# First attention: projected queries and keys, 64x64 score tiles, the mask inside the relative-score table, relative scores started three tiles ahead

### What is the reference?

```
kv = concat(memory, layer_input)           # 128 keys
q = (layer_input @ Wq).reshape(b, q_len, n_head, d_head)
k = (kv @ Wk).reshape(b, kl, n_head, d_head)
v = (kv @ Wv).reshape(b, kl, n_head, d_head)
r = (pe @ Wr).reshape(kl, n_head, d_head)
ac = einsum('bqhd,bkhd->bhqk', q + content_bias, k)
bd = rel_shift(einsum('bqhd,khd->bhqk', q + position_bias, r))
scores = (ac + bd) * (1.0 / np.sqrt(d_head))
scores = where(slf_attn_mask, -1e9, scores)
ctx = einsum('bhqk,bkhd->bqhd', softmax(scores), v)
out = layer_norm(layer_input + ctx @ Wo)
```

### What was edited?

- Setup keeps r (rT) and the weights Wq and Wk (split in hi and lo parts) instead of the tables QK and QR; the difference of the two biases goes through r into the table of relative biases.
- Each tile projects q (8 fp32 matmuls of 128 columns) and k (8 blocks, each three fp32r products of 256 columns). Two heads share a block, one in each 64 rows of the array.
- Relative scores: 16 fp32 matmuls with 64 rows (q by r). Content scores: 32 fp32 matmuls on 64x64 tiles of the array, for both heads of a pair and both batches; the products of the two row halves go to different PSUM banks.
- The matmul that put the mask into PSUM is gone. GpSimd adds mask x constant to the bias table for each tile (128x2064 elements), and the relative scores are added to that.
- One step holds the back half of tile n, the scores and softmax of n+1, the reading back of n+2 and the projections and relative scores of n+3. The scratch has two buffers; the loop is unrolled by four tiles.

```diff
+def walk_ahead(e, units, step):
+
+    def alone(n):
+        step(n // 4, n % 4, lambda d: 0 <= n + d < units)
+
+    for n in range(-3, 4):
+        alone(n)
+    with e.Fori(1, units // 4 - 1) as k:
+        for u in range(4):
+            step(k, u, lambda d: True)
+    for n in range(units - 4, units):
+        alone(n)
...
@@ SyncE @@
+            def step(k, u, has):
+                n = 4 * k + u
+                if has(2):
+                    t, v = n + 2, u % 2
+                    wait_alone(e, sem("l0_rel_written"), 32 * t + 32)
+                    wait_alone(e, sem("l0_rows_done"), 4 * t)
+                    for b in range(2):
+                        e.dma_start(rel_shifted[S * b:S * b + S],
+                                    scratch[v, b][:, S:S + S * KL].rearrange("h (q k) -> q h k", q=S))\
+                            .then_inc(sem("l0_rel_read"), 16)
+                if has(0) and has(4):
+                    wait_alone(e, sem("l0_pkv_done"), 4 * n + 4)
+                    load_tokens(u, n + 4)
+                if has(3):
+                    t, v = n + 3, (u + 1) % 2
+                    wait_alone(e, sem("l0_rel_pad"), t + 1)
+                    wait_alone(e, sem("l0_rel_kept"), 4 * t + 4)
+                    wait_alone(e, sem("l0_rel_read"), 32 * (t - 1))
+                    for b in range(2):
+                        e.dma_start(scratch[v, b].rearrange("h (q c) -> q h c", q=S), rel_sb[S * b:S * b + S])\
+                            .then_inc(sem("l0_rel_written"), 16)
+            walk_ahead(e, NT, step)
...
@@ GpSimd @@
+            def step(k, u, has):
+                n = 4 * k + u
+                piece = 2 * k + u // 2
+                if has(0) and u % 2 == 0:
+                    fetch_expert(piece)
+                if has(3):
+                    t, v = n + 3, (u + 3) % 4
+                    wait_alone(e, sem("l0_kv_loaded"), 48 * 4 if isinstance(t, int) and t < 4 else 48 * t + 48)
+                    wait_alone(e, sem("l0_rel_kept"), 4 * t)
+                    e.tensor_scalar(mask_f, mask8[:, v], MASKED, None, ALU.mult).then_inc(sem("l0_bias_masked"), 1)
+                    wait_alone(e, sem("l0_bias_masked"), 2 * t + 1)
+                    e.tensor_tensor(masked_bias, rel_bias[:, :, :], mask_f.unsqueeze(1).to_broadcast([P, H, KL + 1]), ALU.add)\
+                        .then_inc(sem("l0_bias_masked"), 1)
+                    wait_alone(e, sem("l0_bias_masked"), 2 * t + 2)
+                    wait_alone(e, sem("l0_rel_written"), 32 * t)
+                    e.tensor_copy(rel_sb[:, :, 0:1], masked_bias[:, :, 0:1]).then_inc(sem("l0_rel_pad"), 1)
+                if has(0):
+                    if u % 2 == 0:
+                        split_expert(piece)
+                    else:
+                        store_expert(piece)
                     x_inv_std_pool(e, "l0", n + 1, n, 1)
...
@@ TensorE, setup @@
+            e.wait_ge(sem("l0_gap_wide"), 1)
+            for g in range(4):
+                o = bank()
+                r = slice(DK * (g % 2), DK * (g % 2) + DK)
+                if g == 0:
+                    e.wait_ge(sem("l0_table_drained"), 2)
+                for i in range(4):
+                    ch = 4 * (g // 2) + i
+                    ins = e.matmul(o[:, i * P:(i + 1) * P], gap_wide[r, ch], rT[r, ch], start=True, stop=True)
+                ins.then_inc(sem("l0_table_done"), 1)
+            e.wait_ge(sem("l0_vo_loaded"), 32)
+            for g in range(4):
+                o = bank()
+                for i in range(4):
+                    h = head_at(4 * g + i)
+                    ins = e.matmul(o[:, i * P:(i + 1) * P], wvT[:, h], wo0[:, h], start=True, stop=True)
+                ins.then_inc(sem("l0_table_done"), 1)
+            e.wait_ge(sem("bases"), 1)
...
@@ TensorE, tiles @@
+            def step(k, u, has):
+                n = 4 * k + u
+                v1, v3 = (u + 1) % 2, (u + 3) % 2
+
+                if has(0):
                     for g in range(4):
+                        if has(2):
+                            e.wait_ge(sem("l0_k_kept"), 4 * (n + 2) + g + 1)
+                        elif g == 3:
+                            e.wait_ge(sem("l0_out_added"), n)
+                        else:
+                            e.wait_ge(sem("l0_pkvT_kept"), 4 * n)
+                        e.wait_ge(sem("l0_probs_ready"), 4 * n + g + 1)
                         for i in range(4):
+                            ins = e.transpose(PS[:, g, i * P:i * P + P], probs[:, 4 * g + i], ident[:, :])
+                        ins.then_inc(sem("l0_probsT_done"), 1)
+                if has(1):
+                    t = n + 1
+                    e.wait_ge(sem("l0_q_kept"), 2 * t + 2)
+                    wait_alone(e, sem("l0_k_kept"), 4 * t + 4)
+                    for ch in range(H // 2):
+                        i = ch % 4
+                        for hh in range(2):
+                            g, r = 2 * (ch // 4) + hh, slice(DK * hh, DK * hh + DK)
+                            if i == 0:
+                                if has(2):
+                                    wait_alone(e, sem("l0_rel_kept"), 4 * (n + 2) + g + 1)
+                                else:
+                                    wait_alone(e, sem("l0_rows_done"), 4 * n + g + 1)
+                            for b in range(2):
+                                ins = e.matmul(PS[S * b:S * b + S, 4 + g, i * KL:i * KL + KL],
+                                               q0T[r, v1, ch, S * b:S * b + S], k0T[r, v1, ch, KL * b:KL * b + KL],
+                                               start=True, stop=True, skip_group_check=True)
+                            if i == 3:
+                                ins.then_inc(sem("l0_scores_done"), 1)
+                if has(3):
+                    t = n + 3
+                    e.wait_ge(sem("l0_kv_loaded"), 48 * 4 if isinstance(t, int) and t < 4 else 48 * t + 48)
+                    if has(0):
+                        e.wait_ge(sem("l0_probsT_kept"), 4 * n + 1)
+                    elif has(2):
+                        e.wait_ge(sem("l0_k_kept"), 4 * (n + 2) + 1)
+                    for b in range(2):
+                        ins = e.transpose(PS[:, 0, b * KL:b * KL + KL], kv_in[:, (u + 3) % 4, b], ident[:, :])
+                    ins.then_inc(sem("l0_kvT_done"), 1)
+                if has(0):
+                    for j in range(4):
+                        G, b = j // 2, j % 2
+                        e.wait_ge(sem("l0_probsT_kept"), 4 * n + max(2 * G + 2, min(j + 2, 4)))
+                        if j == 3 and has(3):
+                            e.wait_ge(sem("l0_kv_kept"), 2 * (n + 3) + 2)
+                        e.matmul(PS[:, (j + 1) % 4], kv_in[:, u, b], probsT[:, 8 * G:8 * G + 8, S * b:S * b + S],
+                                 start=True, stop=True).then_inc(sem("l0_pkv_done"), 1)
+                if has(3):
+                    t = n + 3
+                    e.wait_ge(sem("l0_kv_kept"), 2 * t + 1)
+                    for half in range(2):
+                        if has(0):
+                            e.wait_ge(sem("l0_pkvT_kept"), 4 * n + half + 1)
+                        elif has(2):
+                            e.wait_ge(sem("l0_k_kept"), 4 * (n + 2) + half + 2)
                         for i in range(4):
+                            ch = 4 * half + i
+                            ins = e.matmul(PS[:, 1 + half, i * P:i * P + P], w_q0[:, P * ch:P * ch + P], x_own,
+                                           start=True, stop=True)
+                        ins.then_inc(sem("l0_q_done"), 1)
+                if has(0):
+                    for j in range(H):
+                        if j % 8 == 0:
+                            e.wait_ge(sem("l0_pkvT_kept"), 4 * n + (3 if j == 0 else 4))
+                        ins = e.matmul(PS[:, 3, 0:D], pkvT[:, j], VO[:, j], start=(j == 0), stop=(j == H - 1))
+                    ins.then_inc(sem("l0_out_done"), 1)
+                if has(3):
+                    t = n + 3
+                    for half in range(2):
+                        e.wait_ge(sem("l0_q_kept"), 2 * t + half + 1)
                         for i in range(4):
+                            ch = 4 * half + i
+                            for hh in range(2):
+                                g, r = 2 * half + hh, slice(DK * hh, DK * hh + DK)
+                                if i == 0:
+                                    if has(1):
+                                        e.wait_ge(sem("l0_rows_done"), 4 * (n + 1) + g + 1)
+                                    elif has(2):
+                                        e.wait_ge(sem("l0_rel_kept"), 4 * (n + 2) + g + 1)
+                                ins = e.matmul(PS[:, 4 + g, i * KL:i * KL + KL], q0T[r, v3, ch], rT[r, ch],
+                                               start=True, stop=True, skip_group_check=True)
+                                if i == 3:
```

(131 more changed lines are left out.)

363 lines of the change are left out of this document (72 added, 291 removed).

### Where does the old version spend its time?

One profiled execution on the slowest core, in us unless ns is written; L12 is line 12 of the kernel. 1 busy time (PEld: TensorE's weight loads), 2 busy tenths in 40 slices (PEclk: granted clock), 3 DMA queues, 4 the chain that ended last, 5 costly groups with the idle time before them and its releaser, 6 DMA issues. The chain is left out here.

```text
span 2361.0 us, 53547 instructions
## 1 busy us (share of the span) xinstructions
PE 1858.5 (79%) x15946; PEld 1394.0 (59%) x15946; DVE 1403.0 (59%) x4243; ACT 1143.5 (48%) x3419; POOL 852.5 (36%) x1414
## 2 busy tenths in 40 slices
PE   8898998998999877799789977538997886225993
PEld 7666666766767656566566656215665664224772
DVE  3455555545545546487667764786774785224874
ACT  0455455445445543355456643216774774003772
POOL 0112112111112214355456653343442443443774
PEclk6899999999999998899899989668996997556997
DMA  6544444554454530222100000000000000004775
GB/s 167 106 95 108 106 97 96 113 107 97 108 107 90 117 69 0 104 91 92 60 14 16 16 6 0 0 0 1 0 0 11 12 11 10 27 27 129 224 216 168
DMA packets 214228, 166.54 MB, mean 71 GB/s; under 512 B 27216, under 2 KB 188368, under 8 KB 213776
## 3 DMA queue, kind: packets, MB, share of 16 engines
q1 hardware_dynamic: 205584, 142.84, 24.6%
q0 software_dynamic: 8576, 22.88, 2.8%
HBM read 91.92 MB, written 73.76 MB: 70 GB/s over the span
## 5 line engine op out<-in xcount | busy, mean ns | idle before, releaser
L241 POOL TENSOR_SCALAR sb_next_var_eps<-sb_next_moments 128x1 f32<-128x1 f32 (+1 forms) x184 | 43.2, 235 | 697.0 <-DVE sb_next_moments L236 695.8
L634 DVE CUSTOM_DVE_ANT_0 sb_probs<-PS,sb_work 128x128 f32<-128x128 f32 x512 | 113.3, 287 | 303.2 <-DMA sb_work<-rel_scratch 302.1
L788 POOL TENSOR_TENSOR sb_work<-sb_work,sb_cols 128x512 f32<-128x512 f32 x128 | 134.1, 1048 | 318.4 <-ACT sb_work L995 203.4
L682 ACT ACTIVATE sb_probs<-sb_probs,sb_work 128x128 f32<-128x128 f32 x512 | 197.8, 388 | 100.0 <-DVE sb_work L640 100.0
L926 DVE TENSOR_REDUCE sb_work<-PS 128x8 f32<-128x512 f32 x256 | 175.5, 686 | 87.1 <-PE PS L831 85.9
L674 ACT ACTIVATE sb_work<-PS 128x512 f32<-128x512 f32 x128 | 76.4, 597 | 291.5 <-PE PS L532 291.5
L502 PE MATMUL PS<-sb_work,sb_tables 128*128 128x128 f32 x1024 | 143.8, 298 | 64.1 <-ACT sb_work L664 64.1
L809 PE MATMUL PS<-sb_ident,sb_work 128*128 128x128 f32 x1024 | 168.3, 289 | 32.5 <-ACT sb_work L962 27.6
L962 ACT ACTIVATE sb_work<-sb_work 128x512 f32<-128x512 f32 x256 | 161.3, 630 | 59.9 <-DVE sb_work L928 59.2
L928 DVE TENSOR_TENSOR sb_work<-PS,sb_work 128x512 f32<-128x512 f32 x256 | 177.1, 692 | 8.8
L502 PEld LDWEIGHTS PS<-sb_work,sb_tables 128*128 128x128 f32 x1024 | 134.8, 206 | 74.2 <-ACT sb_work L664 70.2
(11 more groups left out here) (272 smaller groups left out, 4357.4 us busy)
## 6 DMA issues: line engine op xcount, KB each, us to landing
rel_scratch<-sb_work SPq DMA_DIRECT2D x64, 516.0 KB, 6.5
sb_work<-rel_scratch SPq DMA_DIRECT2D x64, 512.0 KB, 6.5
expert_rows<-sb_blank SPq DMA_DIRECT2D x36, 520.0 KB, 2.8
sb_w_up<-expert_halves SPq DMA_DIRECT2D x23, 512.0 KB
sb_w_down<-expert_halves SPq DMA_DIRECT2D x23, 512.0 KB
expert_halves<-sb_e_halves POOLq DMA_DIRECT2D x16, 512.0 KB, 8.2
sb_work<-expert_rows SPq DMA_DIRECT2D x23, 260.0 KB
sb_e_raw<-e_W POOLq DMA_DIRECT2D x16, 256.0 KB, 3.0
```

Source lines behind the costliest of these rows:

```text
L682: ins = e.activation(probs[:, v, b, hp], probs[:, v, b, hp], ACT.Exp, bias=neg_max[:, v, b, hp:hp + 1], scale=SCALE0, accum_out=row_sum[:, ...
L788: e.tensor_tensor(k_masked[:, u], k_sb[:, u].rearrange("p (b k) -> p b k", b=2).unsqueeze(2) .to_broadcast([P, 2, 4, S]), col("place").uns ...
```

### How fast was the old version?

| | |
|---|---|
| median of 3 runs | 2361.67 us |
| profiled execution, time / span | 2362.87 / 2361.0 us |
| busy share PE, DVE, ACT, POOL | 79%, 59%, 48%, 36% |
| mean granted TensorE clock | 0.885 |
| 300 to 600 us (first attention): PE, DVE, ACT, POOL busy | 269.8, 163.1, 152.5, 55.7 us |
| the same stretch: granted clock, DMA share | 0.97, 0.47 |
| table products of the setup (L438 to L454) | 6.5 to 45.3 us |
| first transposes of probabilities | 82.2 us |

### What was predicted before the run?

The round-trip loop was taken to bound the tile, with TensorE's work close behind. TensorE's 3.8 us less work and most of 2.5 us idle give 19 us a tile, 190 us less; setup and filling offset: 2175 us, between 2115 and 2265.

### Did it help?

New time over old: 0.9455, so faster.

The changed kernel took 2231.12 us (median of 4 runs, 2229.37 to 2236.13) against 2359.39 us for the kernel before: a ratio of 0.9455, 95% interval 0.9424 to 0.9487. It is 128 us faster; the profiled executions have spans of 2227.8 and 2361.0 us, 133 us apart.

A forecast was written before the change was run, and what follows sets the result against it.

The forecast's parts named there:

- taking that loop away pays only as far as TensorE's own work shrinks: First attention: VectorE waits 102.8 us for shifted rows, but TensorE is busy 269.8 of 300 us, limiting the gain.
- work removed, 14.9 us a tile, and added, 11.1 us: TensorE in the first attention: old groups out, new q, k, relative and content scores in, 3.8 us less a tile.
- 64x64 tiles run one after another: First attention's TensorE: no overlap adds 5.0 and 1.3 us a tile, kernel about 2385 us; slower had chance 0.05.
- TensorE's idle time [...] should mostly go: First attention: 2.5 us a tile of waits, mostly for key projection's evictions and scores' banks, mostly vanish with earlier starts.
- VectorE stays under 14 us a tile, and GpSimd, busy 4.6 us a tile, has room for the table add: First attention: VectorE and ScalarE keep under 14 us a tile and fit; GpSimd can take the table add.
- setup saves 12 us and filling costs 12 us: Before the tile loop: fewer setup table matmuls save 12 us; filling a pipeline of three steps costs some 12 us.

The follow-up runs named there:

- the kernel without the stall: The changed kernel with the four small products of row maxima and negative scale moved from VectorE to ScalarE: 2115.72 us, 0.895 of the kernel before.

### Why was the prediction right, and where its size came from?

The prediction was 2175 us, 187 us faster; the kernel got 128 us faster and landed inside the range. The direction was right, and so was the main reason for it. The size is in part luck: more was to be had than was forecast, 7.8 us a tile instead of 6.3, and a stall that the forecast did not have took 3.9 us of it back.

**The main cause of the gain** is that two limits were moved together. The kernel before was set by the round trip of the relative scores: TensorE's product, VectorE's add, the write to DRAM, the read back, VectorE's row maxima, then the next product. A tile took 25.6 us. Cutting that trip to 2 of 16 heads in the kernel before, with TensorE's work unchanged, gave 100 us and a tile of 22.6 us. Cutting only TensorE's work there, by its mask products, gave 14 us. The change starts the trip one to two steps earlier and thereby frees the tile from it, and it makes TensorE's work smaller as well, so that with the new stall removed the tile is 17.8 us. By tile: 3.0 us from the round trip (1.8 us of idle time, and 1.2 us that the same matmuls take less, the clock at 1.00 instead of 0.97) and 4.8 us with TensorE's leaner work (4.0 us less work, 0.8 us of waits), of which the new stall takes 3.9 us back. The split holds in this order only, since neither limit pays its full amount while the other one stands.

**Step: "taking that loop away pays only as far as TensorE's own work shrinks".** Half right. The loop did bound the kernel, but TensorE was not a second limit of the same height: it idled 2.6 us a tile and worked partly at a lower clock (0.97). With the trip shortened alone it was busy 289 of 300 us at a clock of 1.00, and 3.0 us a tile came without any less work. The forecast had the idle time as a term, but not the clock: the same matmuls went from 23.0 to 21.8 us a tile. In the kernel before, a wait of 2.76 us was followed by a granted clock of 0.68, and 16 records of the projection took 3.09 us instead of 2.17 us.

**Step: work removed, 14.9 us a tile, and added, 11.1 us.** Both were too high, and the errors cancelled. The removed groups measured 12.4 us at full clock, in the kernel before with the short round trip. The forecast had added up busy times of groups that overlap: the two groups of fp32r products of the relative scores are 33.0 and 18.9 us on their own, but 39.8 us together. It had also taken them from a stretch in which the clock was partly low. The added groups measured 8.6 us: the queries 1.8 us (forecast 2.3), the keys 2.95 (3.6), the relative scores 2.0 (2.5), the content scores 1.9 (2.7). So the difference came out at 3.8 us, as forecast (4.0 us by TensorE's whole busy time, 21.8 against 17.8 us a tile), though neither term was right.

**The rival: 64x64 tiles run one after another.** It did not come: 64 records of 128 columns took 31 ns each, where the query product on the whole array took 112 ns for a record of as many columns (1.79 us for 16). With the products of one row half issued together and then those of the other, on the kernel without the stall, the same matmuls took 1.4 us a tile more and the kernel 40 us more, so alternating the halves is part of the gain. The Trainium skill ("TensorEngine Tiling (Array Packing)", Key Properties) says that different tiles can load weights and multiply in parallel, and the 31 ns agree with that.

**Step: "TensorE's idle time [...] should mostly go".** This is the step that failed. The old waits went, but a new one of 3.1 us a tile came, for VectorE, and TensorE's idle time rose from 2.6 to 3.1 us a tile. Nearly all of it has one source: the product of four row maxima with a constant on VectorE, 0.17 us when alone, is held until GpSimd's 4.2 us table add ends when it starts inside that add (451.83 to 454.79 us against 450.56 to 454.76 us). VectorE's split of the inputs stands behind it and TensorE waits for that. After one of the longer of these waits, 3.59 us, TensorE's granted clock was 0.61 for the next 4.4 us and the query products took 3.58 instead of 1.95 us. With only the small product moved to ScalarE the kernel took 2115.7 us; with only the table add cut to one head of 16 it took 2113.6 us. So the stall and the clock behind it cost 115 to 118 us, and they are why the kernel came out at 2231 us.

**Step: VectorE stays under 14 us a tile, and GpSimd, busy 4.6 us a tile, has room for the table add.** The second is true of GpSimd's own time and beside the point: room on an engine says nothing of whom its instruction holds up. The first missed: VectorE was busy 16.8 us a tile (232.5 of 300 us), 3.9 us of it with the four small products; with them on ScalarE it was busy 13.4 us. The Trainium skill ("SBUF — State Buffer", Who interferes with whom) says that VectorE and GpSimd share a pair of SBUF ports, that whichever instruction comes first keeps the pair until it ends, and that a `tensor_scalar` with SBUF operands can be one that needs it. The trace agrees, to 0.03 us in one tile and 0.04 us in the next. By the same section of the Trainium skill a VectorE instruction with at most one input in SBUF, outside the two-port modes, does not contend, and the fused add and maximum, which reads PSUM and SBUF, kept its 0.28 us inside the add. Which port was held was not measured here; that it is the overlap with the add and not the form of the small product is shown by the run with the shortened add, where the same product on VectorE took 0.20 us on average instead of 0.98 us.

**Step: setup saves 12 us and filling costs 12 us.** Too large on both sides. The loop's first TensorE work starts at 37.7 instead of 47.1 us, 9.4 us saved, and the first transposes of probabilities at 75.5 instead of 82.2 us, so filling cost 2.7 us and 6.7 us remained where I had put nothing.

### What carries over to other kernels?

Before a long operation goes to an engine with room, list which short ones of its neighbour will start inside it: here a product of four numbers a partition took up to 3.7 us, on the path to TensorE, and cost 115 us. Where two limits lie close together, as a DRAM round trip (25.6 us a tile) and TensorE's work (22.6 us) did here, shrinking the lower one alone gives little (14 us) and only moving both shows the sum. Price a wait of TensorE with the clock that follows it, not by its length alone. Busy times of groups that overlap do not add up: here 33.0 and 18.9 us were 39.8 us together.

### What was not expected of the hardware?

- A 128x4 product on VectorE took 0.17 us alone and 2.96 and 3.74 us when it started inside a 4.2 us add on GpSimd. On ScalarE it took 0.21 us, also inside the add (at 438.65 us, the add from 438.05 to 442.26 us).
- 64x64 array tiles with the row halves alternating took 31 ns for a record of 128 fp32 columns. Issued one row half after the other they took 40 ns (2.59 us for 64), still not twice as long.
- The same 16 records of the query product took 1.95 us after 2.51 us of idle time and 3.58 us after 3.59 us of it, with a granted clock of 1.00 and 0.61. In the kernel before, 2.76 us of idle time were followed by a granted clock of 0.68 in the next 3 us.
- A read of 512 KB issued right behind a write of 516 KB had a median of 10.1 us from issue to landing, against 6.4 us when it was issued on its own.
